# Key tile 3 as whole fp32 tiles in the last heads too, and the squares of mu on GpSimd

## The chip, the cores and the metric

The program runs on the 8 NeuronCores of one Trainium2 chip, with one batch element for each pair of cores. The metric is the device time of the slowest core, in microseconds (us); lower is better. Engines: PE is TensorE (PEld its weight loads), DVE is VectorE, ACT is ScalarE, POOL is GpSimd, SP is SyncE, whose queue issues the DMAs.

## What is computed

Two layers of a gated cross-attention block. Each adds an attention over 16 heads of 16 columns, and then a feed-forward part, to x (512 tokens, 256 columns for each batch element):

```python
x = x + jnp.tanh(g_xattn[0]) * _L0_xattn_ref(_layernorm(x), ctx, ctx, Wq, bq, Wk, bk, Wv, bv, rel_emb)
x = x + jnp.tanh(g_ffn[0])   * _L0_ffn_ref(_layernorm(x), ...)
x = x + jnp.tanh(g_xattn[1]) * _L1_xattn_ref(_layernorm(x), ctx, Wq, bq, Wk, bk, Wv, bv, Wo, bo)
x = x + jnp.tanh(g_ffn[1])   * _L1_ffn_ref(_layernorm(x), gamma, beta, mu, scale, w1, b1, w2, b2)
# both attentions, for each head:
scores = q @ k.T / sqrt(16)  (+ bias by relative position in layer 0)
attn = softmax(scores) @ v
# the last part normalises mu: mu_unit = mu / max(sqrt(sum(mu ** 2, axis=0)), 1e-12)
```

## The kernel before

A core computes all 16 heads d of its batch element in each attention layer. A head's scores are made transposed, in four key tiles kt of 128 keys by 512 queries. A pair (d, kt) is called a tile here. Per tile:

- `scores(d, kt)` on TensorE: the score product (L621), in the first layer with two more products for the bias (L626, L628). The PSUM bank alternates between two, so a tile's product waits for the exp of the tile two before.
- `exp(d, kt)` on ScalarE (L808) writes the fp32 tile `prob`.
- `remainder` (L940 on VectorE, L1107 on GpSimd) writes `remn`, the fp16 difference between `prob` and its upper 16 bits read as bf16.
- `values(d, kt)` on TensorE: four query tiles. A **split** tile uses eight matmuls, four of bf16 `prob` against 49 columns of v (L656) and four of `remn` against 33 columns (L658). A **whole** tile needs no remainder: four fp32 matmuls against 17 columns (L652; the profile lists each of them as two).

`is_whole` and `on_dve` decide for each tile who does what. Before the change, tile 3 is whole in heads 0 to 11 of the first layer and 2 to 11 of the second. In heads 12 to 15 all four tiles are split, with the remainders of tiles 0, 2 and 3 on VectorE and that of tile 1 on GpSimd. The order is written out by hand: the loop over c and j on TensorE issues `scores(c, j)`, then up to head 11 the products for the row maxima of a head four ahead (L604), then `values` of the tile six places back (LAG = 6). So `values(15, 3)` is the last of 70 places. VectorE does the maxima (L914 in the first layer, L919 in the second) up to the same point, and in heads 12 to 15 only remainders, beside the combine of a group of four heads in pieces (L387, L397, L952).

After the scores of head 15, TensorE has other work between the last value tiles. In the first layer that is the first key projection for the second layer (`next_key_step(0, j)`, L681) ahead of tiles (14,2) and (14,3), the second key projection behind (15,3) (L681), and the column sums of `sq`, the squares of mu (L789). In the second layer it is the transposes of the first half of the output (L672) behind (14,3), and half of the output projection (L794) behind (15,3). ScalarE takes a finished head out of PSUM (`take_out`, L812) and VectorE combines the last group (L378, L382, L387, L397, L952). An engine enters the next part (`ffn_layer` or `expert_layer`) when all engines have ended this one. The squares of mu (L1043) stand on VectorE between its last remainder and the last combine; they write into the buffer of the raw weights, and so wait for `w_low`, GpSimd's eight low parts of the weights (L1054).

Of the kernel before, what the change touches and what calls it, by code (L numbers as in the profile page):

```python
# [18 lines left out]
ALU = mybir.AluOpType  # L19
# [7 lines left out]
H = 16  # L27
# [33 lines left out]
AHEAD = 4  # L61
# [4 lines left out]
WHOLE = ((3,), (3,))  # L66
NWHOLE = 1
WHOLE_FROM = (0, 2)
PAIRS = H // 2
NSLAB = 7  # L70
SLAB = S + NT * P - P
# [8 lines left out]
WP = 4  # L80
# [319 lines left out]
def attention_layer(k, a, layer):  # L400
# [4 lines left out]
    biased = layer == 0  # L405

    max0, tile0, pair0, head0 = layer * 2 * H, layer * TILES, layer * PAIRS, layer * H
    max_made, max_taken, scores_made, exp_done, pv_done, out_taken = (
# [6 lines left out]
    if biased:  # L415
# [5 lines left out]
        chain, mu_sq = map(s, ("chain", "musq"))  # L421
        c1, c2, c3 = two_pi_parts()

    def is_whole(d, kt):
        return kt in WHOLE[layer] and WHOLE_FROM[layer] <= d < H - AHEAD

    def on_dve(d, kt):

        if is_whole(d, kt):
            return False  # L430
        if d >= H - AHEAD:
            return kt != 1
        if is_whole(d, 1):
            return kt == 0 and d % 2 == 0
        if is_whole(d, 3):
            return kt == 0
        return kt == 0 or kt == 2 and d % 2 == 0

    def on_pool(d, kt):
        return not is_whole(d, kt) and not on_dve(d, kt)  # L440
# [26 lines left out]
    def negates(c):  # L467

        return c >= 0 and c % 2 == 0 and c + 2 < H

    def combines(c, behind):

        return BOUNDS.index(c - behind + 1) - 1 if c - behind + 1 in BOUNDS[1:] else None

    with ExitStack() as local:
# [12 lines left out]
        if biased:  # L488
# [3 lines left out]
            mu = k.mu  # L492
            sq = raw[:, 0:KC * ES].rearrange("p (c e) -> p c e", c=KC)
# [23 lines left out]
        with nc.Block() as block:  # L517
# [76 lines left out]
            def _(pe):  # L594
# [13 lines left out]
                def scores(d, kt):  # L608
# [4 lines left out]
                    if kt == 0 and d % 2 == 0:  # L613
                        pe.wait_ge(neg_in[d // 2 % 2], (layer * PAIRS // 2 + d // 4 + 1) * 16)
                    if biased and kt == 0:
# [183 lines left out]
            def _(act):  # L799
# [16 lines left out]
                def copy_neg(p):  # L816
                    act.wait_ge(neg_turned, pair0 + p + 1)
                    if p >= 2:
                        act.wait_ge(neg_in[p % 2], (layer * PAIRS // 2 + p // 2) * 16)
                    act.activation(negT[:, p % 2, :], turn_bank(p), ACT.Copy).then_inc(neg_copied, 1)  # L820
# [75 lines left out]
            def _(dve):  # L896
# [25 lines left out]
                def negate(p):  # L922

                    dve.wait_ge(max_taken, max0 + (p + 1) * 4)
                    if p:
                        dve.wait_ge(neg_cut, 3 * (pair0 + p))
                        dve.wait_ge(neg_turned, pair0 + p - 1)
                    dve.tensor_scalar(negf[:, p % 2, :], mx[:, p % 2].rearrange("p m t -> p (m t)"), -1.0, SHIFT,
                                      ALU.mult, ALU.add).then_inc(neg_cut, 1)
                    dve.wait_ge(neg_cut, 3 * (pair0 + p) + 1)  # L930
                    dve.tensor_copy(neg[:, p % 2, 0, :], negf[:, p % 2, :]).then_inc(neg_cut, 1)
                    dve.wait_ge(neg_cut, 3 * (pair0 + p) + 2)
                    dve.tensor_tensor(neg[:, p % 2, 1, :], negf[:, p % 2, :], neg[:, p % 2, 0, :], ALU.subtract)\
                        .then_inc(neg_cut, 1)
# [93 lines left out]
                for c in range(H):  # L1028
                    if biased and c == H - AHEAD:
                        reduce_phases()  # L1030
                    for kt in range(NT):
                        for step in steps(c, kt):
                            maxima(step // 2, step % 2)
                            if step == 2 * H - 1 and not biased:
                                negate(PAIRS - 1)
                        if on_dve(c, kt):
                            remainder(c, kt)
                        if combines(c, 3) not in (None, GROUPS - 1) and kt >= 1:
                            combine(combines(c, 3), kt - 1)
                if biased:  # L1040
                    dve.wait_ge(k.mu_in, 16)
                    dve.wait_ge(k.w_low, 2 * WP)
                    dve.tensor_tensor(sq[:, :, :], mu[:, :, :], mu[:, :, :], ALU.mult).then_inc(mu_sq, 1)  # L1043
                comb.add(dve, layer, GROUPS - 1)
                for piece in range(3):
                    combine(GROUPS - 1, piece)
# [2 lines left out]
            def _(pool):  # L1049
# [49 lines left out]
                for c in range(H):  # L1099
                    if negates(c) and 0 < c < (H if biased else H - AHEAD):  # L1100
                        negate(c // 2 + 1)
                    for kt in range(NT):
                        if c == 0 and kt == 2:
                            negate(1)
                        if on_pool(c, kt):
                            pool.wait_ge(exp_done, tile0 + c * NT + kt + 1)
                            pool.tensor_tensor(remn[:, c % 2, kt, :], prob[:, c % 2, kt, :],  # L1107
                                               high[:, c % 2, kt, 1::2], ALU.subtract).then_inc(lo_pool, 1)
                    if biased and c == 5:
                        pool.wait_ge(k.bias_gated, 1)  # L1110
                        for t in range(NT):
                            pool.tensor_tensor(k.x[:, t, :], k.x[:, t, :], k.vectors[:, 4, :], ALU.add)\
                                .then_inc(bv_added, 1)
                    if biased and c - 1 in CUT_AT:
                        weight_low(CUT_AT.index(c - 1))
                    if combines(c, 2) not in (None, GROUPS - 1):
                        comb.add(pool, layer, combines(c, 2))


def ffn_layer(k, a):  # L1120
# [664 lines left out]
```

## Time and profile before

| | us |
|---|---|
| median of 3 runs | 284.72 (284.57 to 286.72) |
| profiled execution, its own time | 284.11 |
| its span, slowest core (3) | 282.3 |
| spans of the 8 cores | 278.4 to 282.3 |
| busy: PE / DVE / ACT / POOL on core 3 | 252.5 / 208.0 / 161.7 / 150.8 |
| first attention layer, first to last exp | about 35 to 113 |
| second attention layer's last exp | 233.8 |

The span runs from a core's first instruction to its last. What lies around it in the time of the same execution is 1.8 us. A busy share is an average over the whole span, so what the tails of the attention layers cost has to be read from the timeline there, at 111 to 119 us and 226 to 241 us. Ends of matmuls are modelled in these rows: start-to-start distances are the safer measure.

### The profile page before, as it was taken

To read this page: it belongs to the slowest core of one execution; us is meant where nothing else is said; L and a number is where in the kernel's file an instruction comes from. 1 tells how busy PE (TensorE), PEld (TensorE's weight loads), DVE (VectorE), ACT (ScalarE), POOL (GpSimd) and SP (SyncE) were. 2 spreads that over 40 slices of the span, in tenths; PEclk is the share of its full clock that TensorE was granted. 3 is DMA by queue.
4 is the path that set the end of the run, shared out by engine and by line. 5 is a ranking of instruction groups with operands and counts; after the bars stand their busy time and mean duration, and the time that the engine had idled before them with its cause. 6 is when DMAs were issued, how large, how long until landed. Compare 5 with 4: busy or idle time off the path is not lost. (4 is left out here: it accounts for less than half of the span.)

```text
span 282.3 us, 5488 instructions; the slowest of 8 cores (278.4 to 282.3 us)
## 1 busy us (share of the span) xinstructions
PE 252.5 (89%) x2014; PEld 162.2 (57%) x2014; DVE 208.0 (74%) x439; ACT 161.7 (57%) x322; POOL 150.8 (53%) x193
## 2 busy tenths in 40 slices
PE   8599899999999998996979888888999987989995
PEld 3345555666666754574867433245666756547684
DVE  3457587677897999889992537899999998565113
ACT  3377585566666685465795552367777795043510
POOL 5736437558999778054767361367979871100000
PEclk9799999999999999999999999799999997999999
DMA  6679587875756310025000362610000000410001
GB/s 142 219 185 284 173 170 192 181 197 106 209 127 183 112 42 2 0 100 127 0 0 0 114 167 56 190 37 3 3 1 3 3 4 0 174 72 0 0 2 37
DMA packets 18805, 25.52 MB, mean 90 GB/s; under 512 B 2230, under 2 KB 13914, under 8 KB 18650
## 3 DMA queue, kind: packets, MB, share of 16 engines
q1 hardware_dynamic: 17722, 24.77, 32.7%
q10 hardware_dynamic: 1056, 0.39, 0.5%
q8 instruction: 16, 0.26, 0.4%
q14 instruction: 11, 0.09, 0.1%
HBM read 20.12 MB, written 4.98 MB: 89 GB/s over the span
## 5 line engine op out<-in xcount | busy, mean ns | idle before, releaser
L808 ACT ACTIVATE prob<-a_sb 128x512 f32<-128x512 f32 x128 | 74.2, 596 | 41.8 <-PE a_sb L628 24.0
L1107 POOL TENSOR_TENSOR remn<-prob 128x512 f16<-128x512 f32 x57 | 65.1, 1153 | 27.2 <-ACT prob L808 26.6
L914 DVE CUSTOM_DVE_ANT_0 a_mb<-a_mb,a_slabh 128x512 f32<-128x512 f32 x64 | 42.8, 714 | 16.8 <-issue 16.8
L621 PE MATMUL a_sb<-qs,ks 98*128 98x512 bf16 x128 | 49.0, 383 | 1.8 <-DMA qs<-a_negT 1.1
L940 DVE TENSOR_TENSOR remn<-prob 128x512 f16<-128x512 f32 x49 | 50.1, 1049 | 0.0
L604 PE MATMUL a_mb<-ks,qs 96*128 96x512 bf16 x128 | 38.7, 388 | 3.5 <-DVE a_mx L919 3.0
L919 DVE TENSOR_REDUCE a_mx<-a_mb 128x2 f32<-128x1024 f32 x32 | 37.6, 1209 | 2.5 <-PE a_mb L604 2.5
L656 PE MATMUL a_ob<-v,prob 128*128 128x49 bf16 x424 | 35.7, 186 | 3.1 <-DVE remn L940 3.0
L656 PEld LDWEIGHTS a_ob<-v,prob 128*128 128x128 bf16 x424 | 30.4, 98 | 10.8 <-DVE remn L940 5.2
L658 PE MATMUL a_ob<-v,remn 128*128 128x33 bf16 x424 | 34.6, 179 | 0.0
L626 PE MATMUL a_sb<-a_slabh,anti 128*128 128x256 f32 (+1 forms) x64 | 34.5, 539 | 0.0
L658 PEld LDWEIGHTS a_ob<-v,remn 128*128 128x128 f16 x424 | 26.7, 97 | 10.5 <-issue 0.7
L652 PEld LDWEIGHTS a_ob<-v,prob 128*128 128x128 f32 x176 | 23.0, 193 | 0.3
L628 PE MATMUL a_sb<-a_slabl,antih 128*128 128x256 f16 (+1 forms) x64 | 22.4, 350 | 0.0
L652 PE MATMUL a_ob<-v,prob 128*128 128x17 f32 x176 | 21.2, 253 | 0.0
L604 PEld LDWEIGHTS a_mb<-ks,qs 96*128 96x128 bf16 x128 | 11.6, 100 | 14.6 <-DVE a_mx L919 7.7
L621 PEld LDWEIGHTS a_sb<-qs,ks 98*128 98x128 bf16 x128 | 14.2, 111 | 5.4 <-issue 1.6
L1186 PE MATMUL ff_yb<-w2p,ff_hidp 128*128 128x256 f32 x96 | 13.0, 287 | 3.8 <-POOL ff_hidp L1323 3.8
L192 POOL TENSOR_TENSOR prob<-prob,part 128x512 f32<-128x512 f32 x5 | 5.9, 1181 | 18.3 <-ACT prob L1200 11.0
L1323 POOL TENSOR_TENSOR ff_hidp<-remn,ff_hidp 128x512 fp32r<-128x512 f32 x8 | 10.2, 1284 | 9.3 <-ACT remn L1226 9.1
L1186 PEld LDWEIGHTS ff_yb<-w2p,ff_hidp 128*128 128x128 f32 x96 | 11.9, 188 | 5.3 <-POOL ff_hidp L1323 5.2
L628 PEld LDWEIGHTS a_sb<-a_slabl,antih 128*128 128x128 f16 x64 | 6.1, 96 | 13.7 <-issue 11.4
(244 smaller groups left out, 473.7 us busy)
## 6 DMA issues: line engine op xcount, KB each, us to landing
a_slabh<-bias_high SPq DMA_DIRECT2D x16, 320.0 KB, 5.0
a_slabl<-bias_low SPq DMA_DIRECT2D x16, 160.0 KB, 5.9
a_work<-in_L_ffn_W SPq DMA_DIRECT2D x8, 256.0 KB, 5.9
wt<-in_L_w SPq DMA_DIRECT2D x7, 256.0 KB, 5.7
key_stacks<-part SPq DMA_DIRECT2D x3, 384.0 KB, 3.1
qs<-query_stacks SPq DMA_DIRECT2D x2, 576.0 KB, 7.0
ks<-key_stacks SPq DMA_DIRECT2D x2, 576.0 KB, 8.1
qs<-in_L_ffn_w SPq DMA_DIRECT2D x1, 1024.0 KB
```

The costliest lines, as they stand in the source:

```text
L604: mm = pe.matmul(mbank[step % 2][:, m, :], k.qs[0:KROWS, d, t * P:t * P + P], k.ks[0:KROWS, d, :], start=True, stop=True)
L621: mm = pe.matmul(sbank[n % 2][:, :], k.ks[0:KALL, d, kt * P:kt * P + P], k.qs[0:KALL, d, :], start=True, stop=True)
L626: pe.matmul(sbank[n % 2][:, 0:cols], k.anti[:, :], slabh[:, d % NSLAB, x0:x0 + cols].bitcast(F32R), start=False, stop=True, skip_group_che ...
L628: mm = pe.matmul(sbank[n % 2][:, 0:cols], k.antih[:, :], slabl[:, d % NSLAB, x0:x0 + cols], start=False, stop=True, skip_group_check=True)
L652: mm = pe.matmul(obank[buf][:, qt * 64:qt * 64 + 1 + DH], prob[:, buf, kt, qt * P:qt * P + P], k.v32[:, WHOLE[layer].index(kt), d, :], sta ...
L656: pe.matmul(obank[buf][:, qt * 64:qt * 64 + VW], hi(buf, kt, qt), k.v[:, kt, d, :], start=kt == 0 and qt == 0, stop=False, skip_group_chec ...
L658: mm = pe.matmul(obank[buf][:, qt * 64:qt * 64 + VLO], remn[:, buf, kt, qt * P:qt * P + P], k.v[:, kt, d, 0:VLO], start=False, stop=kt == ...
L808: act.activation(prob[:, d % 2, kt, :], sbank[n % 2][:, :], ACT.Exp).then_inc(exp_done, 1)
L914: ins = dve.tensor_tensor_reduce(out=mbank[step % 2][:, m, :], in0=mbank[step % 2][:, m, :], in1=back, scale=1.0, scalar=LOWEST, op0=ALU.a ...
L919: dve.tensor_reduce(mx[:, p % 2, d % 2, 2 * g:2 * g + 2], mbank[step % 2][:, :, :], AX.X, ALU.max)\
L940: dve.tensor_tensor(remn[:, d % 2, kt, :], prob[:, d % 2, kt, :], high[:, d % 2, kt, 1::2], ALU.subtract).then_inc(lo_dve, 1)
L1107: pool.tensor_tensor(remn[:, c % 2, kt, :], prob[:, c % 2, kt, :], high[:, c % 2, kt, 1::2], ALU.subtract).then_inc(lo_pool, 1)
```

## The change

`is_whole` is also true for tile 3 of heads 14 and 15 in the first layer and of heads 12 to 15 in the second. `on_dve` asks `is_whole` first, so VectorE loses the remainders of these six tiles, and `values` takes its fp32 branch for them, which waits for the exp and not for a remainder. The counts of semaphores follow from the same functions (`place`). The squares of mu move from VectorE to the end of GpSimd's first attention layer, with the same two waits; that of `w_low` is then one for GpSimd's own work.

```diff
 WHOLE_FROM = (0, 2)
+WHOLE_AGAIN = (H - 2, H - AHEAD)
...
     def is_whole(d, kt):
-        return kt in WHOLE[layer] and WHOLE_FROM[layer] <= d < H - AHEAD
+        return kt in WHOLE[layer] and (WHOLE_FROM[layer] <= d < H - AHEAD or d >= WHOLE_AGAIN[layer])
...
-                if biased:
-                    dve.wait_ge(k.mu_in, 16)
-                    dve.wait_ge(k.w_low, 2 * WP)
-                    dve.tensor_tensor(sq[:, :, :], mu[:, :, :], mu[:, :, :], ALU.mult).then_inc(mu_sq, 1)
                 comb.add(dve, layer, GROUPS - 1)
...
+                if biased:
+                    pool.wait_ge(k.mu_in, 16)
+                    pool.wait_ge(k.w_low, 2 * WP)
+                    pool.tensor_tensor(sq[:, :, :], mu[:, :, :], mu[:, :, :], ALU.mult).then_inc(mu_sq, 1)
```

Line numbers of the changed kernel are one higher up to the remainders (L621 is L622, L940 is L941) and three lower on GpSimd (L1107 is L1104).

VectorE, end of the first layer. `remn<-prob` is a remainder; the rows begin with the combine's reciprocal between tiles (14,0) and (14,2). Before:

```order
L387 RECIPROCAL co_rec<-oraw 128x16
L940 TENSOR_TENSOR remn<-prob 128x512
L397 TENSOR_TENSOR co_out<-co_whole,co_rec 128x4x64
L940 TENSOR_TENSOR remn<-prob 128x512
L952 SCALAR_TENSOR_TENSOR x<-co_out,gate,x 128x4x64
L940 TENSOR_TENSOR remn<-prob 128x512 x3
L1043 TENSOR_TENSOR a_work<-mu 128x512
L378 TENSOR_TENSOR co_small<-oraw 128x256
```

and now:

```order
L388 RECIPROCAL co_rec<-oraw 128x16
L941 TENSOR_TENSOR remn<-prob 128x512
L398 TENSOR_TENSOR co_out<-co_whole,co_rec 128x4x64
L953 SCALAR_TENSOR_TENSOR x<-co_out,gate,x 128x4x64
L941 TENSOR_TENSOR remn<-prob 128x512 x2
L379 TENSOR_TENSOR co_small<-oraw 128x256
```

Tile (14,3), one of the last three, and the squares (`a_work<-mu`) are gone.

GpSimd, end of the first layer (`w2p` is a low part of the weights, L517/L518 the end of the part). Before:

```order
L382 TENSOR_TENSOR co_whole<-oraw,co_small 128x256
L1107 TENSOR_TENSOR remn<-prob 128x512
L1054 TENSOR_TENSOR w2p<-a_work,w2p 128x512
L1107 TENSOR_TENSOR remn<-prob 128x512
L517 UNCONDITIONAL_BRANCH
```

and now:

```order
L383 TENSOR_TENSOR co_whole<-oraw,co_small 128x256
L1104 TENSOR_TENSOR remn<-prob 128x512
L1051 TENSOR_TENSOR w2p<-a_work,w2p 128x512
L1104 TENSOR_TENSOR remn<-prob 128x512
L1118 TENSOR_TENSOR a_work<-mu 128x512
L518 UNCONDITIONAL_BRANCH
```

The squares stand behind its last remainder, tile (15,1).

TensorE, end of the first layer, at the second of the two single steps of the first key projection (`ctxT,wt`). Before:

```order
L656 MATMUL a_ob<-v,prob 128x49
L658 MATMUL a_ob<-v,remn 128x33
L681 MATMUL a_mb<-ctxT,wt 128x512
L656 MATMUL a_ob<-v,prob 128x49
L658 MATMUL a_ob<-v,remn 128x33
```

and now:

```order
L657 MATMUL a_ob<-v,prob 128x49
L659 MATMUL a_ob<-v,remn 128x33
L682 MATMUL a_mb<-ctxT,wt 128x512
L653 MATMUL a_ob<-v,prob 128x17 x4
L657 MATMUL a_ob<-v,prob 128x49
L659 MATMUL a_ob<-v,remn 128x33
```

The four pairs of tile (14,3) are four fp32 matmuls now. The same stands at the end of the part, ahead of the second key projection (x2) and the sums of the squares. Before:

```order
L656 MATMUL a_ob<-v,prob 128x49
L658 MATMUL a_ob<-v,remn 128x33
L681 MATMUL a_mb<-ctxT,wt 128x512 x2
L789 MATMUL a_mb<-a_work,ones 128x256 x2
L517 UNCONDITIONAL_BRANCH
```

and now:

```order
L657 MATMUL a_ob<-v,prob 128x49
L659 MATMUL a_ob<-v,remn 128x33
L653 MATMUL a_ob<-v,prob 128x17 x4
L682 MATMUL a_mb<-ctxT,wt 128x512 x2
L790 MATMUL a_mb<-a_work,ones 128x256 x2
```

Tile (15,3), the last one, is whole too.

## Rows read from the trace of the kernel before

**Rows 1.** Page, 40 slices of the span: granted TensorE clock of core 3 in tenths.

```profile
PEclk9799999999999999999999999799999997999999
```

**Rows 2.** Cores: span, mean granted clock.

```profile
core 1: 282.2 us, clock 0.986
...
core 3: 282.3 us, clock 0.982
```

**Rows 3.** Groups by line: out<-in, count, busy us, mean ns, idle before.

```profile
L808 ACT ACTIVATE prob<-a_sb 128x512 f32<-128x512 f32 x128 | 74.2, 596 | 41.8 <-PE a_sb L628 24.0 <-PE a_sb L621 15.7 <-PE a_ob L658 0.4
L1107 POOL TENSOR_TENSOR remn<-prob 128x512 f16<-128x512 f32 x57 | 65.1, 1153 | 27.2 <-ACT prob L808 26.6
L940 DVE TENSOR_TENSOR remn<-prob 128x512 f16<-128x512 f32 x49 | 50.1, 1049 | 0.0
...
L812 ACT ACTIVATE oraw<-a_ob 128x196 f32<-128x196 f32 x32 | 10.6, 333 | 4.9 <-PE a_ob L658 4.9
```

**Rows 4.** Timeline of TensorE, core 3, second layer: start us, length us.

```profile
205.55 0.39 PE L621 MATMUL a_sb<-qs,ks 98*128 98x512 bf16 x1
...
206.59 0.38 PE L621 MATMUL a_sb<-qs,ks 98*128 98x512 bf16 x1
...
207.44 0.38 PE L621 MATMUL a_sb<-qs,ks 98*128 98x512 bf16 x1
...
207.86 0.38 PE L621 MATMUL a_sb<-qs,ks 98*128 98x512 bf16 x1
```

**Rows 5.** Timeline of TensorE, core 3, end of the first layer.

```profile
114.24 0.19 PE L656 MATMUL a_ob<-v,prob 128*128 128x49 bf16 x1
...
115.64 0.20 PE L656 MATMUL a_ob<-v,prob 128*128 128x49 bf16 x1 [0.22 <-DVE remn L940]
...
115.87 1.96 PE L681 MATMUL a_mb<-ctxT,wt 128*128 128x512 f32 x4
117.67 1.03 PE L789 MATMUL a_mb<-a_work,ones 128*128 128x256 f32 x4
```

**Rows 6.** Timeline of GpSimd and VectorE, core 3, end of the first layer.

```profile
110.42 1.49 POOL L1107 TENSOR_TENSOR remn<-prob 128x512 f16<-128x512 f32 x1
...
113.71 1.88 DVE L940 TENSOR_TENSOR remn<-prob 128x512 f16<-128x512 f32 x3
...
116.42 0.43 DVE L378 TENSOR_TENSOR co_small<-oraw 128x256 f32<-128x256 f32 x1 [0.23 <-ACT oraw L812]
```

**Rows 7.** Waits, then timeline of TensorE, core 3, end of the second layer.

```profile
PE a_ob L656 <- DVE remn L940: 1.8, 3, 0.7
...
237.74 2.68 PE L794 MATMUL a_mb<-wt,ctxT 128*128 128x256 f32 x8
240.26 0.59 PE L1641 MATMUL a_mb<-identb 128*128 128x512 bf16 x2
```

**Rows 8.** Core 3: score products (14,1), (15,3), then a window (busy us, granted clock, DMA).

```profile
229.25 0.39 PE L621 MATMUL a_sb<-qs,ks 98*128 98x512 bf16 x1
...
233.31 0.38 PE L621 MATMUL a_sb<-qs,ks 98*128 98x512 bf16 x1
...
236.00:237.00 1.00, 1.00 (x16) 0.94 (x15) 1.00 (x3) 0.44 (x2) 0.00 (x0) 0.50 0.00 0
```

**Rows 9.** Timeline of TensorE on core 4, end of the second layer.

```profile
234.59 1.97 PE L794 MATMUL a_mb<-wt,ctxT 128*128 128x256 f32 x8
236.40 0.59 PE L1641 MATMUL a_mb<-identb 128*128 128x512 bf16 x2
```

**Rows 10.** TensorE on core 1, heads 12 and 13, then the window there (busy us, clock).

```profile
226.79 0.61 PE L621 MATMUL a_sb<-qs,ks 98*128 98x512 bf16 x1
...
228.76 0.59 PE L621 MATMUL a_sb<-qs,ks 98*128 98x512 bf16 x1
...
229.47 0.59 PE L621 MATMUL a_sb<-qs,ks 98*128 98x512 bf16 x1
...
228.00:230.00 2.00, 2.00 (x19) 1.44 (x19) 1.76 (x2) 0.65 (x3) 1.04 (x1) 0.50 0.01 2
```

## Prediction

> **What bounds the kernel now.** The page gives TensorE (PE) as busy for most of the span, and its clock row [rows 1] shows the few slices where it ran below full speed: on core 3 the slice from 233 to 240 us is one. The view of the cores [rows 2] says that core 3 comes last, with core 1 just behind, and the time is that of the last. The groups by line [rows 3] give the prices on the other engines: ScalarE 0.60 us for a tile of exp and 0.33 us to take a head out, VectorE (DVE) 1.05 us on average for the remainder of a split tile, GpSimd (POOL) 1.15 us. The change touches only the last heads of each attention layer, so I read the timeline there.
>
> In both tails VectorE is late. It has three tiles of every head from 12 on, TensorE waits for its remainders, and the last one is followed at once by the last tile on TensorE. First layer [rows 5]: the last tile starts at 115.64 after a wait, the second key projection (L681) runs from 115.87 and the sum of squares (L789) from 117.67, after which the layer is over. Second layer: 1.8 us of waits for remainders [rows 7], then the half output projection (L794) from 237.74, and the layer is over soon after 240.26.
>
> **The price of a whole tile on TensorE.** From one score product to the next with one value tile between them: 207.86 - 207.44 = 0.42 us with a split tile, 206.59 - 205.55 = 1.04 us with a whole one [rows 4]. So a whole tile costs TensorE 0.62 us more at full clock, though it streams fewer columns. Core 1 shows the same pair at the lower of the two clock levels (granted 0.5, that is 1.2 GHz): 229.47 - 228.76 = 0.71 against 228.76 - 226.79 = 1.97, so 1.26 us more [rows 10]. Six tiles become whole: 2 in the first layer, 4 in the second. VectorE loses six remainders, 0.6 us each where GpSimd is idle (1.88 us for three [rows 6]), more beside it, since the mean over all is 1.05 [rows 3].
>
> **First layer, tail.** Between score product (15,3) and the end TensorE also does the first key projection, so it is already the later engine when tile (14,3) comes at 114.24; tiles (14,3), (15,0), (15,1) follow back to back. Now (14,3) takes 0.83 instead of 0.21, the three split tiles of head 15 take 0.21 each, and (15,3) takes 0.83: 114.24 + 0.83 + 0.63 + 0.83 = 116.53, where before the last tile ended at 115.87. The waits for VectorE that go away are the 0.2 and 0.4 us in that stretch; they are in this sum. **Loss 0.65 us**, and the take-out, the combine and both ends of the layer move with it. This part takes work off an engine that would have been free in time and puts it on the one that ends last. Low bound: 0, if half of the 1.24 us of longer time lay hidden behind the key projection, which nothing in [rows 4] shows; high bound: all of it, if the waits only move.
>
> **Squares of mu.** On VectorE they lay between the last remainder and the take-out of head 15: the combine (L378) started at 116.42, directly on that take-out, so removing them gains nothing [rows 6]. On GpSimd they stand behind its last remainder (110.42 + 1.49 = 111.91) and are needed by L789 at 117.67 or later. No row shows this operation on GpSimd; its remainders of the same size take 1.15 on average and 1.49 beside VectorE, so the squares end by 113.5, 4 us early. Their only price is that VectorE's operations beside them stretch, by nothing to 1.5 us. VectorE's last remainder, now (15,2), would end at 115.59 - 0.60 - 0.60 = 114.39 without that, and TensorE wants it at 114.24 + 0.83 + 0.42 = 115.49. So 0 to 0.4 us; I take 0. The Trainium skill (SBUF — State Buffer, Who interferes with whom) says that a VectorE operation with two SBUF inputs and a GpSimd operation that reads SBUF exclude each other for a whole instruction, so by it the squares would push VectorE back by their full length, and moving work from one to the other would relieve neither. By that page the sum would be 0.1 to 0.4 us worse.
>
> **Second layer, tail, on core 3.** I replay it from the first product that changes. After score product (14,1) at 229.25 [rows 8] tile (12,3) is whole; from there TensorE follows its own work and ScalarE's exps (four of 0.6 and a take-out of 0.33 a head [rows 3], 2.5 to 2.7 us; TensorE's head is now 4 x 0.42 + 0.62 = 2.3). Waiting for the exps of (14,2) and (14,3), it comes to score product (15,3) at about 233.6, 0.3 later than before (233.31), but with the remainders ready: (14,1), (14,2) by 234.26, (14,3) to 235.1, the four transposes (0.38), three split tiles (0.63), (15,3) whole (0.83): the projection L794 starts at 236.9, not 237.74. **Gain 0.8 us.** VectorE has two tiles per head left, 2.1 us at its mean, and none of them is late in this replay. Bounds: 0, if the four longer tiles (2.5 us) eat all of the idle time that they meet (1.8 us named for VectorE, the rest for exps), and 1.8 if they hide wholly behind ScalarE.
>
> A second term is the clock. On core 3 it stood at 0.50 from 236 on [rows 8], right behind the stretch in which TensorE waited for VectorE. L794 took 240.26 - 237.74 = 2.5 us there, and 236.40 - 234.59 = 1.8 on core 4, at full clock [rows 9]. With most of these waits filled I expect no fall here: **gain 0.7 us** on cores like 3. The Trainium skill (TensorE: Matmul & The Clock Gate, A second HAM failure mode) says that short idles between groups of matmuls make the clock fall and rise again. Here the trace agrees, with 1.8 us of such waits ahead of the fall.
>
> **Sum for core 3:** +0.65 - 0.8 - 0.7 = -0.85 us. But the slowest core counts, and core 1 was 0.1 us behind core 3 without having this late fall: its clock had been low earlier, as the window from 228 to 230 shows [rows 10]. With a full clock throughout it would now end like core 3's replay, 0.5 us behind it, since it entered the tail that much later (an estimate from the two timelines): about -0.35 us against the span of 282.3. Against the profiled execution's 284.11 (span 282.3 and 1.8 around it) that is 283.8; the median of the three runs is 284.72, 0.6 higher, so 284.4. **I predict 284.5 us**, a wash.
>
> **Rivals.**
> (a) *The early clock fall, now dear.* Two of eight cores (1 and 5) ran heads 12 and 13 at 1.2 GHz. Replayed on core 1: one whole tile at the low level (+1.26), three at the full one (+1.86), less some 1.6 us of waits for VectorE and ScalarE behind them: L794 would start 1.4 to 1.5 us later than before. With the first layer's 0.65 core 1 ends 2.1 us later: 284.11 + 2.0 = 286.1, or 286.7 against the median. If the fall hits a core a little ahead of it, half of that: 285.3. It decides as soon as one of the three or four late cores is hit. For it: what makes the clock fall at 227 lies ahead of everything that changes. Against: it was hidden before and hit two cores only.
> (b) *Faster.* The first layer costs nothing since TensorE overlaps more than [rows 4] say, and the second gives 0.8 and 0.7 on every late core: 284.7 - 1.5 = 283.2.
> (c) *The late fall stays.* The waits shrink, yet the clock still falls behind them. Then the whole tiles (14,3), (15,3) run partly at the low level: +0.65 - 0.8 + 0.6 = +0.45, 285.2.
> (d) *The change does nothing in the second layer* because the bound is really the chain from exp to score product: then only the first layer's loss is left, 285.4. Against it: the 1.8 us of waits named for VectorE [rows 7].
>
> **How the numbers follow.** Forecast 0.42, (a) 0.28, (b) 0.10, (c) 0.12, (d) 0.08. The range must hold the forecast, (c), (d), most of (a) and part of (b): 283.2 to 286.8. All cases lie within 1% (2.8 us) of 284.72, which is about what a measurement of this kernel can tell from no change; a deviation beyond that needs an effect that I haven't seen. Faster by over 1%: 0.04, slower by over 1%: 0.07, same: 0.89.
>
> **What would show it.** In the first layer: last value tile's end to L789's end unchanged (2.8 us), the step from (14,3) to the last tile's end 2.3 us instead of 1.6, next layer 0.6 later relative to score product (15,3). In the second: no wait of TensorE for a remainder beyond 0.2 us in heads 14 and 15, VectorE idle between remainders for the first time, clock 1.00 through L794 on most cores. Squares on GpSimd at 1.2 to 1.7 us. The forecast is wrong if a whole tile behind a key projection costs much less than 0.62, if the waits for remainders stay, or if the last core had its low clock in heads 12 and 13.

## Result: 1.5% slower, and the profile after

| us | before | after |
|---|---|---|
| median | 285.58 (283.46 to 300.41, 8 executions) | 289.81 (287.88 to 294.38, 8 executions) |
| ratio after / before, 95% interval | | 1.0155 [1.0117, 1.0194] |
| profiled execution, its own time | 284.11 | 289.05 |
| span of the slowest core | 282.3 | 287.2 |

The forecast was 284.5 us, with a range of 283.2 to 286.8. The ratios leave out executions in which one die ran behind the other, the profiled one of after among them (five of after are kept, and in each the lowest core has a mean clock of 0.946 to 0.963), and where too few were kept I read the profiled execution core by core.

Page of after, its row of the granted clock (40 slices) and its groups by line, to be held against [rows 1, 3]. It is that of core 2, whose span of 287.2 us is the same as core 4's:

```profile
PEclk9999999999999999999999999799999855999999
...
L1104 POOL TENSOR_TENSOR remn<-prob 128x512 f16<-128x512 f32 x57 | 64.5, 1146 | 30.2 <-ACT prob L809 29.6
...
L941 DVE TENSOR_TENSOR remn<-prob 128x512 f16<-128x512 f32 x43 | 42.3, 1000 | 5.4 <-ACT prob L809 5.4
```

The six remainders are gone (43 for 49), VectorE now waits for exps (5.4 us), as forecast. But late in the span two slices at 5 tenths follow one at 8, where before one slice at 7 stood. The view of the cores (span, mean granted clock), to be held against [rows 2]:

```profile
core 3: 286.1 us, clock 0.963
core 4: 287.2 us, clock 0.956
core 5: 279.0 us, clock 0.992
core 6: 278.5 us, clock 0.993
core 7: 283.4 us, clock 0.994
```

The kernel has split into two kinds of cores. Over all eight executions of after, 28 of 64 core spans have a mean clock below 0.97; in the 92 kept executions of before, taken beside the runs below, it is 4 of 736. The 19 spans of after at 0.99 or more average 280.4 us, the 18 below 0.96 average 287.8.

Where they part: busy time in windows of 2 us (sum; PE, PEld, DVE, ACT, POOL; then granted clock, DMA share, GB/s) on core 4 of after:

```profile
222.00:224.00 2.00, 1.87 (x31) 1.46 (x31) 1.93 (x3) 1.57 (x4) 1.11 (x2) 1.00 0.00 0
224.00:226.00 2.00, 1.73 (x17) 1.48 (x14) 1.97 (x5) 1.63 (x4) 0.00 (x0) 0.67 0.00 0
226.00:228.00 2.00, 2.00 (x21) 1.44 (x22) 0.23 (x2) 0.68 (x2) 1.04 (x1) 0.50 0.01 2
...
234.00:236.00 2.00, 2.00 (x18) 1.44 (x18) 0.14 (x1) 0.65 (x3) 1.04 (x1) 0.50 0.00 0
...
242.00:244.00 2.00, 2.00 (x6) 1.55 (x6) 1.44 (x4) 1.73 (x3) 0.00 (x0) 0.50 0.01 4
244.00:246.00 2.00, 1.81 (x6) 0.90 (x4) 0.00 (x0) 0.00 (x0) 0.00 (x0) 0.71 0.00 0
```

The clock falls between 224 and 226 us, at the place of the early fall [rows 10], and stays at 0.50 (1.2 GHz) to beyond 244, through heads 12 to 15 and the half projection, with TensorE busy in every microsecond. In the profile's sense of busy nothing is waited for: the length is made by the clock. Core 5 of before fell at the same place, with split tiles behind it, and was back by 232:

```profile
228.00:230.00 2.00, 2.00 (x28) 1.29 (x27) 2.00 (x4) 1.79 (x5) 2.00 (x2) 0.50 0.03 8
230.00:232.00 2.00, 2.00 (x44) 1.46 (x43) 2.00 (x4) 1.78 (x5) 1.04 (x2) 0.76 0.01 4
232.00:234.00 2.00, 1.40 (x32) 1.07 (x28) 2.00 (x3) 1.30 (x3) 0.55 (x1) 1.00 0.00 0
```

Core 7 of after in the same heads (its tail is some 4 us later):

```profile
228.00:230.00 2.00, 1.72 (x20) 1.44 (x19) 1.93 (x6) 1.74 (x4) 0.07 (x1) 1.00 0.00 0
...
236.00:238.00 2.00, 2.00 (x37) 1.87 (x33) 0.70 (x1) 1.63 (x4) 0.82 (x1) 1.00 0.00 0
238.00:240.00 2.00, 2.00 (x36) 1.97 (x34) 0.00 (x0) 1.02 (x3) 0.00 (x0) 1.00 0.00 0
```

The same view of core 3 before, 2 to 3 us earlier for the same work (its score product (15,3) starts at 233.3, that of core 7 at 236.0):

```profile
234.00:236.00 2.00, 0.89 (x18) 0.80 (x19) 2.00 (x5) 0.50 (x2) 0.00 (x0) 0.94 0.00 0
```

On core 7 the waits ahead of the late fall are filled (2.00 us busy, before 0.89), and the late fall [rows 8] is gone.

One figure for each core sums this up, below called the **last stretch**: from the start of the last maximum (L919) to the first matmul of the expert layer (L1397). Before: 16.0 to 16.4 us on the three cores without a late fall, 16.9 to 17.1 on the five with it. After: 15.5 to 15.6 on cores 5 to 7, 20.2 on core 0 (low for about 10 us), 22.4 to 23.6 on cores 1 to 4 (about 17 to 20 us). From that matmul to the end of the span all cores of both kernels take 41.1 or 41.2 us.

TensorE's timeline on core 4 has the prices (start, length):

```profile
224.67 0.61 PE L622 MATMUL a_sb<-qs,ks 98*128 98x512 bf16 x1
225.07 1.73 PE L653 MATMUL a_ob<-v,prob 128*128 128x17 f32 x8
226.63 0.59 PE L622 MATMUL a_sb<-qs,ks 98*128 98x512 bf16 x1
...
241.70 3.33 PE L795 MATMUL a_mb<-wt,ctxT 128*128 128x256 f32 x7
```

A step with a whole tile takes 226.63 - 224.67 = 1.96 us, as in [rows 10] (at full clock, on core 6, 1.04). On core 4 the last stretch is 7.6 us longer than before: 5.9 up to the start of L795 and 1.7 from there on.

The first layer's tail on core 3 of after, to be held against [rows 5, 6]:

```profile
110.84 1.48 POOL L1118 TENSOR_TENSOR a_work<-mu 128x512 f32<-128x512 f32 x1
...
111.35 1.26 DVE L398 TENSOR_TENSOR co_out<-co_whole,co_rec 128x256 f32<-128x256 f32 x1
...
113.21 0.96 PE L653 MATMUL a_ob<-v,prob 128*128 128x17 f32 x8
...
115.59 1.96 PE L682 MATMUL a_mb<-ctxT,wt 128*128 128x512 f32 x4
...
117.39 0.81 PE L790 MATMUL a_mb<-a_work,ones 128*128 128x256 f32 x3
```

From tile (14,3) to the second key projection it takes 115.59 - 113.21 = 2.38 us, before 115.87 - 114.24 = 1.63: a loss of 0.75. The squares take 1.48 us on GpSimd and stretch VectorE's L398 beside them from 0.41 to 1.26 us.

### The profile page after: what moved, and what is told of

It is laid out like the page before. It is cut to its first block and busy times, and to the rows that moved or that the text cites. A ratio compares the mean times of both kernels' runs of the same rounds, so it can differ in the third digit from the quotient of the medians.

```text
span 287.2 us, 5482 instructions; the slowest of 8 cores (278.5 to 287.2 us)
## 1 busy us (share of the span) xinstructions
PE 260.1 (91%) x2014; PEld 169.8 (59%) x2014; DVE 201.1 (70%) x432; ACT 162.1 (56%) x322; POOL 152.7 (53%) x194
## 5 line engine op out<-in xcount | busy, mean ns | idle before, releaser
L1104 POOL TENSOR_TENSOR remn<-prob 128x512 f16<-128x512 f32 x57 | 64.5, 1146 | 30.2 <-ACT prob L809 29.6
L622 PE MATMUL a_sb<-qs,ks 98*128 98x512 bf16 x128 | 50.6, 396 | 2.7 <-DMA qs<-a_negT 2.0
L941 DVE TENSOR_TENSOR remn<-prob 128x512 f16<-128x512 f32 x43 | 42.3, 1000 | 5.4 <-ACT prob L809 5.4
L657 PE MATMUL a_ob<-v,prob 128*128 128x49 bf16 x400 | 34.4, 188 | 1.1 <-DVE remn L941 0.9
L657 PEld LDWEIGHTS a_ob<-v,prob 128*128 128x128 bf16 x400 | 29.4, 99 | 7.8 <-DVE remn L941 2.6
L659 PE MATMUL a_ob<-v,remn 128*128 128x33 bf16 x400 | 33.1, 180 | 0.0
L653 PEld LDWEIGHTS a_ob<-v,prob 128*128 128x128 f32 x224 | 32.4, 212 | 0.9 <-issue 0.5
L659 PEld LDWEIGHTS a_ob<-v,remn 128*128 128x128 f16 x400 | 25.9, 98 | 11.0 <-issue 2.0
L653 PE MATMUL a_ob<-v,prob 128*128 128x17 f32 x224 | 30.4, 269 | 0.0
L629 PE MATMUL a_sb<-a_slabl,antih 128*128 128x256 f16 (+1 forms) x64 | 22.4, 350 | 0.0
L622 PEld LDWEIGHTS a_sb<-qs,ks 98*128 98x128 bf16 x128 | 14.7, 115 | 6.2 <-issue 1.8
L813 ACT ACTIVATE oraw<-a_ob 128x196 f32<-128x196 f32 x32 | 10.7, 333 | 7.2 <-PE a_ob L653 7.2
L193 POOL TENSOR_TENSOR prob<-prob,part 128x512 f32<-128x512 f32 x5 | 5.9, 1181 | 16.4 <-ACT prob L1201 10.3
```

Of the source, the lines that this page charges most:

```text
L622: mm = pe.matmul(sbank[n % 2][:, :], k.ks[0:KALL, d, kt * P:kt * P + P], k.qs[0:KALL, d, :], start=True, stop=True)
L653: mm = pe.matmul(obank[buf][:, qt * 64:qt * 64 + 1 + DH], prob[:, buf, kt, qt * P:qt * P + P], k.v32[:, WHOLE[layer].index(kt), d, :], sta ...
L657: pe.matmul(obank[buf][:, qt * 64:qt * 64 + VW], hi(buf, kt, qt), k.v[:, kt, d, :], start=kt == 0 and qt == 0, stop=False, skip_group_chec ...
L659: mm = pe.matmul(obank[buf][:, qt * 64:qt * 64 + VLO], remn[:, buf, kt, qt * P:qt * P + P], k.v[:, kt, d, 0:VLO], start=False, stop=kt == ...
L941: dve.tensor_tensor(remn[:, d % 2, kt, :], prob[:, d % 2, kt, :], high[:, d % 2, kt, 1::2], ALU.subtract).then_inc(lo_dve, 1)
```

## The experiments

Two theories at the start. **A**: a low clock that begins near 226 us is kept low by the whole tiles of heads 12 to 15. **B**: the first layer's delay shifts the second layer into a bad pattern. "Low" lengths are sums over windows of 1 us.

**One part at a time.** Second layer alone (squares and first layer as before):

```diff
+WHOLE_AGAIN = (H, H - AHEAD)
```

> The second layer's heads 12 to 15 alone have key tile 3 whole; the first layer and the squares of mu are as before. Theory A (once the clock has fallen, whole tiles in heads 12 to 15 hold it at the lower level up to the end of the attention): nearly all of the loss is here, on a core whose clock falls near 226 us the stretch from the last exps to the expert layer's first product is 22 us or more and on a core with full clock 15.5 us; median 4 to 5 us less the first layer's 0.75, so 288.5 to 289.5 us against about 285.3. Theory B (the first layer's delay of 0.75 us is what shifts the second layer into the bad pattern): this kernel has the second layer's gain only, 284 to 285 us.

Median 290.16 us of four executions (284.73 to 293.74). In the profiled one, the fastest, cores 0 and 5 fell near 230 us and stayed low for about 10 us (last stretch 20.2), the six others never fell (15.5 to 15.6); no core fell near 226, so its 22 us were not put to the test here. In the other three, 12 of 24 core spans have a mean clock between 0.951 and 0.97. The loss is in the second layer, and B, which forecast 284 to 285 us, falls.

First layer and squares alone:

```diff
+WHOLE_AGAIN = (H - 2, H)
```

> The first layer's heads 14 and 15 alone have key tile 3 whole, and the squares of mu are on GpSimd; the second layer is as before. The two timelines give 0.75 us of loss in the first layer's tail (2.38 us from tile (14,3) to the last tile's end instead of 1.63). Theory A: median about 286.0 us against 285.3, no stretch at the lower clock in heads 12 to 15 of the second layer that lasts over 8 us. Theory B: 288 us or more.

285.26 us, ratio 1.0006 [0.9983, 1.003], 0.7 under theory A's median; no core low for over 7 us in the tail.

Squares alone (`WHOLE_AGAIN = (H, H)`):

> Only the squares of mu move from VectorE to GpSimd; no tile becomes whole. Both theories: no difference, ratio 0.998 to 1.002; the square takes 1.2 to 1.7 us on GpSimd, and a VectorE operation beside it is stretched by up to 0.9 us without delaying the last remainder. The shares of low clock on the cores show what is normal for the kernel before: falls of some 3 to 4 us each.

285.22 us, ratio 1.0015 [0.9991, 1.004]. The median is as forecast, but the last remainders are delayed, against the forecast; the timeline shows it. Core 3:

```profile
110.25 1.48 POOL L1118 TENSOR_TENSOR a_work<-mu 128x512 f32<-128x512 f32 x1
...
110.76 1.25 DVE L398 TENSOR_TENSOR co_out<-co_whole,co_rec 128x256 f32<-128x256 f32 x1
...
113.67 0.20 PE L657 MATMUL a_ob<-v,prob 128*128 128x49 bf16 x1 [0.63 <-DVE remn L941]
```

With the tiles still split, VectorE's 0.84 us are late for TensorE: from L681's first product to the next layer's first step on ScalarE (L1197) it takes 9.8 us on every core, before 8.9.

First layer's whole tiles alone, squares on VectorE:

> Key tile 3 is whole in heads 14 and 15 of the first layer alone; the squares of mu stay on VectorE and the second layer is as before. The runs so far give, from the first product of the second key projection's line to the first statistics of the next layer, 8.95 us in the kernel before, 9.65 with whole tiles and the squares on GpSimd, and 9.80 with the squares on GpSimd alone. Theory P (TensorE's longer tiles cost 0.6 to 0.75 us in this tail, as in the prediction, and the squares' 0.8 us lies beside it): 9.6 us here. Theory Q (the squares on GpSimd are the whole loss, since they stretch VectorE's operation beside them from 0.41 to 1.25 us, and whole tiles take back what waits they leave): 8.9 to 9.1 us here.

9.6 us in that stretch on all cores. So each part alone costs 0.7 to 0.8 us, and both together 0.7 (9.7 in the changed kernel): one makes TensorE late, the other VectorE, side by side. Theory P holds for the whole tiles, and what Q says of the squares is true only without them.

**What keeps the clock low.** 32 bf16 products of 49 columns in place of a whole tile's four fp32 ones, in the second layer's heads 12 to 15:

```diff
+                    if narrow:
+                        for again in range(NT):
+                            for i in range(2 * NT):
...
+                                mm = pe.matmul(to, hi(buf, kt, qt), k.v[:, kt, d, :], start=False, stop=True,
```

> The changed kernel, but in the second layer's heads 12 to 15 the four fp32 products of a whole tile (17 columns each) are replaced by 32 bf16 products of 49 columns, four times the high half's products of the split tile, 28 of them into a spare bank; the low half of that tile's share of the output is left out. Waits, remainders on VectorE and the time on TensorE at full clock (about 0.83 us a tile) stay those of the changed kernel; what differs is the kind of product. Theory A in its narrow form (fp32 products of 17 columns are what holds the clock low): the clock comes back within 4 to 8 us of a fall, median 284.5 to 286.5 us. Theory A in its wide form (any longer work of TensorE there costs it the recovery, or the fall comes from what replaces the waits): 288.5 to 290.5 us as in the changed kernel.

284.23 us, ratio 0.9973 [0.995, 0.9996]. Cores still fall early (0, 2 and 6 from 224), but are back after about 7 us at most, and no core falls late: last stretch 15.4 where nothing fell. This is very nearly what the prediction forecast for the changed kernel.

The same with 17 columns (`k.v[:, kt, d, 0:1 + DH]`):

> As the run in which 32 bf16 products stood for the four fp32 ones (heads 12 to 15 of the second layer), but each with 17 columns instead of 49; the low half of that tile's share of the output is left out again. If fp32 as such is what holds the clock low, this is as with 49 columns, 283.5 to 285 us. If it is the little that narrow products stream, it goes the way of the changed kernel: low stretches of 10 us and more, median 287 to 290 us. Each tile takes about 0.8 us at full clock in both, by the 26 ns from one bf16 product to the next.

283.97 us, ratio 0.9959 [0.9929, 0.9988]. Core 0:

```profile
224.00:226.00 2.00, 1.74 (x9) 1.59 (x9) 1.92 (x4) 1.38 (x4) 0.21 (x1) 0.60 0.00 0
...
228.00:230.00 2.00, 2.00 (x43) 1.44 (x42) 1.27 (x2) 1.57 (x3) 1.83 (x3) 0.50 0.03 8
230.00:232.00 2.00, 1.93 (x28) 1.22 (x27) 1.38 (x4) 1.52 (x4) 1.22 (x1) 0.70 0.00 0
232.00:234.00 2.00, 2.00 (x63) 1.69 (x62) 0.85 (x3) 1.53 (x4) 1.00 (x1) 1.00 0.00 0
```

It falls where core 4 of after falls and recovers by 232. Being narrow alone is not what holds the clock; but there are 32 of these products where the whole tile has four.

fp32 products of 128 columns in their place:

```diff
+                    for qt in range(NT if broad else 0):
+                        mm = pe.matmul(mbank[0][:, 1, 0:P], prob[:, buf, kt, qt * P:qt * P + P], k.ident,
+                                       start=True, stop=True)
```

> The changed kernel, but in the second layer's heads 12 to 15 the four fp32 products of a whole tile have 128 columns (against the identity, into a spare bank) instead of 17; that tile's share of the output is left out. A product of this shape and type takes 0.27 us against 0.26 in the profile, so the time on TensorE at full clock is nearly the same. If fp32 products of any width hold a low clock low: low stretches of 10 us and more on the cores that fall, median 288 to 291 us, as in the changed kernel. If it is the narrow fp32 products alone: low stretches of 3.4 to 6.8 us, median 284 to 286 us.

284.98 us, ratio 0.9977 [0.9935, 1.002]. Core 2:

```profile
226.00:228.00 2.00, 2.00 (x16) 1.45 (x16) 0.42 (x1) 0.65 (x2) 1.04 (x1) 0.50 0.01 2
...
232.00:234.00 2.00, 1.73 (x24) 1.36 (x23) 1.32 (x3) 1.95 (x5) 0.00 (x0) 1.00 0.00 0
```

Being fp32 alone isn't it either: of the four kinds tried only the four products that are both, fp32 and 17 columns wide, keep a low clock low. All three substitutes also stream more than they do, so these runs alone don't tell the kind of product from the little that it streams. The run with a wide product added behind each whole tile, below, streams more too and stays low all the same, which speaks for the kind. The 128 columns were those of an identity matrix; whether other values would do the same was not tried.

The kernel before with four such fp32 products as dead work ahead of the split products of key tile 3 in heads 12 to 15:

```diff
+                    for qt in range(NT if not biased and d >= H - AHEAD and kt == 3 else 0):
+                        pe.matmul(mbank[0][:, 1, 0:1 + DH], prob[:, buf, kt, qt * P:qt * P + P],
+                                  k.v32[:, 0, d, :], start=True, stop=True)
```

> The kernel before, with all its split tiles and remainders, plus four fp32 products of 17 columns into a bank that nothing reads, ahead of the split products of key tile 3 in heads 12 to 15 of the second layer: 0.83 us more of TensorE's work a head at full clock, nothing else changed. If the fp32 products themselves hold a low clock low, cores that fall near 226 us stay low for over 10 us here too, where they come back after 3.4 to 6.8 us in the kernel before: median 289 us or more. If what holds it is the waits that the change takes away or moves, the low stretches stay short and the time grows by the added work alone, 286 to 288 us.

291.32 us in the profiled execution, 291.77 in the other one kept; the ratio, 1.0164 [0.9939, 1.0389], is too wide by itself. But all eight cores are low for about 10 to 24 us, with a last stretch of 21.9 to 25.2; none of before's is over 17.1. The added work by itself is 4 x 0.83 = 3.3 us at full clock. Core 4, already low at 224:

```profile
236.00:238.00 2.00, 2.00 (x22) 2.00 (x19) 1.23 (x2) 0.53 (x2) 0.00 (x0) 0.50 0.00 0
...
244.00:246.00 2.00, 2.00 (x7) 1.18 (x5) 0.09 (x1) 0.06 (x1) 0.00 (x0) 0.50 0.00 0
```

The added products are enough for long low stretches; it doesn't take the removal of remainders or waits.

One wide bf16 product behind each whole tile of heads 12 to 15:

```diff
+                    if whole and not biased and d >= H - AHEAD:
+                        pe.wait_ge(max_taken, max0 + 2 * H - 1)
+                        k.fill(pe, mbank[0][:, 1, :], 1)
```

> The changed kernel with one wide bf16 product (128x512, into a bank that nothing reads) behind each of the four whole tiles in the second layer's heads 12 to 15: work is added (0.21 us each at full clock, 0.43 at the lower level), nothing is taken away. Theory A (whole tiles in heads 12 to 15 with nothing wide enough beside them hold the lower clock): the low stretches end within 4 to 8 us, the stretch from the last maximum to the expert layer's first product falls from 20 to 23.6 us to under 18 on cores that fell, median 284.5 to 286.5 us. Theory C (the length of low clock comes from the work being later, not from its kind): 290 to 291 us, slower by the added work.

293.34 us, ratio 1.0287 [1.0233, 1.0341], where the changed kernel has 1.0155: worse, and outside both forecasts. Five cores fell, for 17 to 24 us. Core 1:

```profile
234.00:236.00 2.00, 2.00 (x9) 1.55 (x10) 0.65 (x1) 0.60 (x1) 1.04 (x1) 0.50 0.00 0
...
246.00:248.00 2.00, 1.84 (x5) 0.56 (x3) 0.00 (x0) 0.00 (x0) 0.00 (x0) 0.50 0.00 0
```

Such products behind the tiles do not bring a low clock back; there they are only more work at half speed.

**What starts the fall.** Key tile 3 split also in heads 10 and 11, on the kernel before:

```diff
-        return kt in WHOLE[layer] and WHOLE_FROM[layer] <= d < H - AHEAD
+        return kt in WHOLE[layer] and WHOLE_FROM[layer] <= d < H - (6 - 2 * biased)
```

> The kernel before, with key tile 3 split also in heads 10 and 11 of the second layer, that is one whole tile less in each of the two heads where the maxima have ended. If whole tiles in a stretch without maxima start the early fall (224 to 228 us), it is gone from all cores and only the late fall near 234 us stays: all cores near 17.0 us in the stretch to the expert layer's first product, and more if GpSimd, which gets the two remainders, falls behind: 284 to 286 us. If the early fall comes from the waits there, it stays on about a third of the cores.

286.88 us, ratio 1.0064 [1.004, 1.0089]: neither forecast. All eight cores fell between 224 and 227 us. This run can't clear the whole tiles, since it makes another cause. Core 3:

```profile
222.00:224.00 2.00, 0.58 (x10) 0.28 (x8) 2.00 (x2) 1.45 (x4) 2.00 (x3) 1.00 0.00 0
224.00:226.00 2.00, 1.54 (x26) 1.03 (x26) 1.90 (x6) 0.90 (x2) 1.18 (x1) 0.72 0.00 0
...
234.00:236.00 2.00, 0.58 (x11) 0.58 (x11) 2.00 (x4) 0.53 (x2) 0.49 (x1) 0.78 0.00 0
```

TensorE stood idle for 1.4 of 2 us around both falls, waiting for remainders of VectorE (1.75 us up to 224.33, 1.42 us up to 235.43).

Heads 14 and 15 alone whole (`WHOLE_AGAIN = (H, H - 2)`):

> Second layer alone, heads 14 and 15 alone whole, everything else as before. Between the early fall near 226 us and the first whole tile near 234 us there are now two heads without fp32 tiles, so a core that falls early should be back at full clock ahead of them, as in the kernel before, and the waits ahead of the late fall are gone: no low stretch over 7 us, stretch from the last maximum to the expert layer's first product 15.5 to 16.2 us, median 283.5 to 284.7 us. If the clock stays low here too for 10 us and more, it doesn't take fp32 tiles in heads 12 and 13 for that: median 287 us or more.

289.44 us in the profiled execution, and a miss: five cores fell at 235 or 236 and stayed low for about 7 us (four) and 10 us (one), where in the profile of before such a fall is over in about 3. Core 1:

```profile
234.00:236.00 2.00, 0.79 (x17) 0.57 (x17) 2.00 (x4) 1.51 (x4) 1.18 (x2) 0.98 0.00 0
236.00:238.00 2.00, 1.94 (x16) 1.95 (x17) 1.54 (x3) 0.00 (x0) 0.00 (x0) 0.50 0.00 0
...
244.00:246.00 2.00, 2.00 (x6) 0.82 (x4) 0.00 (x0) 0.00 (x0) 0.00 (x0) 0.50 0.00 0
```

VectorE's remainders of heads 12 and 13 still make TensorE wait, the late fall comes, and the last whole tile now lies in it. That this tile lengthens the fall is shown weakly: kernels with only split tiles there had late falls of about 7 us too (four of eight cores with heads 10 and 11 split, none of 10 us). The forecast for early falls held: cores 3 and 4 fell at 228 and 225 and were back after about 3 and 7 us, ahead of the whole tiles (last stretch 15.8 and 16.4).

The wide product behind the whole tiles of heads 10 and 11 instead, in the changed kernel (`10 <= d < 12` in the edit above):

> The changed kernel itself, with one wide bf16 product behind the whole tiles of heads 10 and 11 of the second layer and nothing else. The reading so far: a fall near 224 to 228 us starts in those heads, two wide products there prevent it, and fp32 tiles behind it only decide how long it lasts. Then no core has a low stretch in the tail, the first layer costs its 0.7 us, the stretch from the last maximum to the expert layer's first product is 15.8 us on every core, and the median is 284 to 285 us where the changed kernel has 289.8. If the first layer's part has a share in the falls, several cores still fall and stay low for 10 us and more: 287 us or more.

286.69 us (283.9 to 287.79), ratio 0.9995 [0.9949, 1.004]. No early fall on any core, and 15.8 us on six; two fell near 232 instead, low for about 10 us (20.4), so the median misses the forecast. Two products in the right place take back most of the change's loss.

The same in the kernel before:

> The kernel before with only the two wide products behind the whole tiles of heads 10 and 11, which tells what they give by themselves. The early falls (two cores of eight in the profile of before) should go; the late fall near 235 us, which follows the waits for VectorE in heads 12 to 15, should stay and come on nearly all cores: 17.0 to 17.3 us for the last stretch on all cores, median 284.8 to 285.6 us, no gain. If the late falls go too, it is 283.5 to 284.3 us, and the gain of the version with whole tiles is that of the wide products.

285.42 us, ratio 1.0008 [0.9971, 1.0044]: no early fall, a late one on all eight cores, last stretch 17.0 to 18.1. By themselves they give nothing. In the seven profiles with wide products behind the whole tiles of heads 10 and 11 no core of 56 fell before 230 us; in before and the three runs whose second layer is as before it was 13 of 32. So these products prevent the early fall. Whether it takes their width, or any work there would do, was not tried.

**A version that beats both.** Whole tiles in the second layer's heads 12 to 15 alone, and one wide product behind the whole tiles of

- heads 10 to 15:

> The second layer alone has its last heads whole, the first layer and the squares of mu are as before, and the wide products stand behind the whole tiles of heads 10 to 15. Theory A: with them also in heads 10 and 11, where the clock falls first (224 to 228 us), there are hardly any falls in the tail at all; the cores then run the stretch at 15.5 us plus up to 0.6 for the added products instead of 16.0 to 17.0, median 283 to 284.5 us against about 284.9. Theory C: as the kernel with the second layer alone, 288 us or more.

284.36 us, ratio 0.9982 [0.9971, 0.9992]. Repeated:

> Repeat in more rounds of the version with six wide products (heads 10 to 15), beside the one with four: no low stretch in the tail of any core, last stretch 16.5 us, median 284.0 to 284.6 us, ratio to the kernel before 0.997 to 0.999. If one core in eight falls here too, the ten executions of the first run were luck, and the ratio is 1.00 or more.

284.18 us, 0.997 [0.9954, 0.9987]; 16.5 us on every core in both.

- heads 10 and 11:

> Whole tiles in heads 12 to 15 of the second layer alone, first layer and squares as before, and one wide bf16 product behind the whole tiles of heads 10 and 11 alone. If those two products are what kept the clock from falling in the run that had six of them, this one has no low stretch in the tail either and saves the other four (0.21 us each, less where TensorE waited): stretch from the last maximum to the expert layer's first product 15.6 to 16.0 us on all cores instead of 16.5, median 283.6 to 284.2 us against about 284.9. If the products in heads 12 to 15 are needed too, some cores fall and stay low for 10 us and more, and the median is 287 us or more.

284.61 us in the profiled execution, with 15.8 us on every core; ratio 0.9968 [0.991, 1.0026]. Five of the six executions kept (283.54 to 286.39) lie above the forecast of 283.6 to 284.2: a miss in the median. Repeated:

> Repeat, in more rounds, of the second layer's whole tiles in heads 12 to 15 with wide products behind those of heads 10 and 11, first layer and squares as before: no low stretch in the tail, 15.8 us on every core in place of 16.0 to 17.1 for its last stretch. The last core enters this stretch as late as before, so 1.2 us of gain at most: ratio to the kernel before 0.994 to 0.998, median 283.7 to 284.4 us on an undisturbed chip.

286.07 us, 0.9985 [0.9938, 1.0033]; one core of the profiled execution fell at 232 (20.4 us), and the median misses the forecast for that.

- heads 10 to 13:

> Second layer alone whole in heads 12 to 15, wide products behind the whole tiles of heads 10 to 13. With two products (heads 10 and 11) one or two cores of eight still fell near 232 us and stayed low for 10 us; with six none fell in ten executions, at 16.5 us for the last stretch. If the falls near 232 us start between the tiles of heads 12 and 13, four products prevent them too: 16.1 to 16.3 us on all cores, all granted means above 0.98, median 283.9 to 284.3 us. If they start behind head 13, one core in eight falls as with two products, and the median is 285.5 to 286.5 us.

**283.70 us (283.26 to 284.26), ratio 0.9951 [0.9929, 0.9973]**, and in the profiled execution 16.2 us on every core and no fall in the tail. In the other seven, 2 of 56 core spans have a mean clock below 0.98, against the forecast of none, and none is below 0.97. The 0.5% comes from one set of eight executions. Core 5:

```profile
224.00:226.00 2.00, 1.87 (x26) 1.35 (x26) 1.93 (x4) 1.35 (x4) 1.07 (x2) 1.00 0.00 0
226.00:228.00 2.00, 1.95 (x21) 1.55 (x20) 1.97 (x5) 1.69 (x5) 0.22 (x1) 1.00 0.00 0
...
234.00:236.00 2.00, 2.00 (x36) 1.69 (x34) 0.69 (x1) 1.31 (x3) 1.02 (x1) 1.00 0.00 0
```

## Where the prediction was right and where it failed

- **Price of a whole tile**: right at both levels (steps of 1.04 and 1.96 us).
- **First layer, 0.65 us**: measured 0.75 in the changed kernel, 0.7 with the whole tiles alone. Too small to show in a median.
- **Squares at nothing**: right in the sum (9.7 us in the stretch against 9.6 without them), for the reason given: the whole tile leaves VectorE 1.1 us (115.49 - 114.39), and the squares take 0.8 of them. Without whole tiles they cost 0.8 us. The Trainium skill (SBUF — State Buffer, Who interferes with whom) makes the two operations exclude each other; the rows agree here, with L398 at 1.25 to 1.26 us instead of 0.41 beside a square of 1.48. It started 0.5 us into the square and lost 0.8, not the full length, and the 0.1 to 0.4 us that the prediction worked out by that page did not come.
- **Second layer, waits 0.8 and late fall 0.7**: right in kind where the clock is full, the first a little large. From the last maximum to the half projection it is 12.85 us on cores 5 to 7 of after, against 13.5 on core 3 before: 0.6. From there to the expert layer it is 2.7 against 3.4: 0.7. Against cores that had no fall the whole gain is 0.5.
- **Sum over cores**: this step failed. The forecast gave core 1 "a full clock throughout", and rival (a) priced a core that falls early at 1.4 to 1.5 us, with "one whole tile at the low level (+1.26), three at the full one (+1.86)". In their place: a core that falls early stays at 1.2 GHz through all four whole tiles and the half projection, 5.3 to 7.6 us longer than before in the last stretch (22.4 to 23.6 us on cores 1 to 4, where they had 16.0 to 17.1). The rival's mechanism was right; its price supposed that the clock comes back behind whole tiles as it does behind split ones. Its chance of 0.28 was too low as well. Even at two cores in eight, and if cores fall independently (an estimate), one of three or four late cores is hit with a chance of 0.58 to 0.68; at 13 in 32, of 0.79 to 0.88. In each of the eight executions of after at least one core's mean clock is below 0.97. The prediction's last sign of being wrong, that the last core has its low clock in heads 12 and 13, is what happened.
- **"With most of these waits filled I expect no fall here"**: true for the fall near 235 us, though core 0 fell at 232; and the reasoning behind it, that waits make the clock fall and busy time holds it up, isn't enough. Core 4 was busy for 1.87 and 1.73 of 2 us around the start of its fall and for 2.00 of 2.00 throughout it.

That the falls near 232 us with two wide products start between the tiles of heads 12 and 13 fits the runs with two and four, but was not tried apart. Why some cores fall and others don't is open: in the profiled execution of after, cores 5 and 6 reached these heads as early as cores 1, 3 and 4, and did not fall. In that of before, cores 4 and 5 start the same products within 0.01 us of each other from 208.6 to 223.7 us, and only core 5 falls, so a core's own work up to there does not decide it.

## What to carry to other kernels

A replacement that is cheap at full clock must also be priced for what it does to the clock: here fp32 products of 17 columns took 0.62 us more a tile, and cost 5 to 8 us once the clock had fallen. Read the granted clock core by core and ask which instructions run next if it falls at its usual place; the slowest of eight cores pays for the unluckiest. Prevention was worth more than a cure: the whole tiles with four wide products ahead of the fall gave 0.5% over the kernel before, wide products behind it made things worse.

## What the hardware showed that I had not expected

A TensorE that the profile counts as busy can stay at 1.2 GHz for about 20 us (core 4 of after, 224 to 245 us, busy all the time from 226 to 244). The Trainium skill (TensorE: Matmul & The Clock Gate, Part 1: The HAM clock gate) has the clock follow how busy the engine has lately been; the rows here differ, and depend on the products: with 32 bf16 products of the same width, or four fp32 ones of 128 columns, in the same place for nearly the same time (last stretch 15.4 and 15.8 us at full clock, 15.5 with whole tiles), low stretches end after about 3 to 7 us.

The same fall can have two beginnings: idle time (0.58 of 2.00 us busy ahead of it with heads 10 and 11 split) and a stretch that is nearly full but holds whole tiles without the maxima's wide products (1.87 and 1.73 busy), which two wide products prevent. That the whole tiles start it is not shown: with them split, the waits that came in their place started it on all eight cores.
